# One fused four-layer kernel: activation tables loaded by hand, the variance ahead of the MLP products, another order of the opening, pixels grouped during an MLP

### What is the reference?

```python
# layer 0: depthwise 3x3 convolution, norm, GELU, then a deformable convolution (16 groups, 9 points)
xn = ln(xh, ln1_g, ln1_b)
xproj = xn @ inp_w + inp_b
x1 = jax.nn.gelu(ln(x1, dwln_g, dwln_b), approximate=False)
offset = x1 @ off_w + off_b
m = jax.nn.softmax((x1 @ mask_w + mask_b).reshape(B, H, W, G, P), axis=-1)
core = dcnv3_core(xproj, offset, m)
xh = xh + (core @ out_w + out_b)
h = jax.nn.gelu(ln(xh, ln2_g, ln2_b) @ mlp_w1 + mlp_b1, approximate=False)
xh = xh + (h @ mlp_w2 + mlp_b2)
# layer 1: attention over all 1024 positions of an image
energy = jnp.einsum('bnc,bcm->bnm', q, k) + q @ pos
att = jax.nn.softmax(energy, axis=-1)
out = jnp.einsum('bcn,bmn->bcm', v, att).reshape(Bz, Cc, Ww, Hh)
# layer 2: norm, attention in 8x8 windows plus a 9x9 depthwise convolution of v, norm, MLP
out = (out + gz) @ proj_w.T + proj_b
h = jax.nn.gelu(h @ fc1_w.T + fc1_b, approximate=False) @ fc2_w.T + fc2_b
# layer 3: queries from a norm of x; keys and values from patches of 4x4 and of 8x8 pixels; norm, MLP
xp1 = _patch_embed(x, conv1_w, conv1_b, P1)
xp2 = _patch_embed(x, conv2_w, conv2_b, P2)
h = jax.nn.gelu(h @ w1 + b1, approximate=False) @ w2 + b2
```

### What was edited?

Four things change.

- Every table load of ScalarE is written out (`preload_act_table`), and the one-column activations are gone. The MLP blocks load the table of the next block at their end (Exp after layer 0, Sqrt after layer 2), patch embedding loads Exp at its end; the loads at the start of the MLPs, of the attention blocks and of patch embedding go. In the opening, Gelu is loaded behind `hat_x(0, 0)`.
- In the MLPs the variance of the second half comes ahead of the first product and its spreads right behind it, with two filler matmuls fewer.
- In the opening, VectorE adds the convolution and takes the first distances earlier, ScalarE takes the first exponentials after the squares, and TensorE takes the variances ahead of the offsets of tiles 2 and 3, with five filler matmuls ahead. The comparison with the strip's number is 11 small `tensor_scalar` instead of one `tensor_tensor`. Steps of the softmax sums, one distance and the low weight parts move to other units of the loop.
- GpSimd groups the upper rows of pixels during layer 2's MLP; ScalarE and GpSimd do four groups each instead of eight in patch embedding, and TensorE multiplies 32 of the 64 8x8 taps ahead of the 4x4 embedding.

```diff
--- before.py
+++ after.py
@@ -202,10 +204,6 @@
     def ps(self, name, shape):
         return self.ctx.enter_context(self.nc.psum_tensor(f"{self.tag}_{name}", list(shape), F32))
 
-    def table(self, act, func, of, tag=""):
-
-        act.activation(self.sb(f"table_{func.name}{tag}", [P, 1])[:, :], of, func)
-
     def sem(self, name):
         self.used.append(self.nc.alloc_semaphore(f"{self.tag}_{name}"))
         return self.used[-1]
...
@@ -423,12 +418,11 @@
                 if split is not None:
                     pe.wait_ge(*split)
                 keep_busy(pe, banks[:, 2, :], w1[0], 3)
+                norm.variance(pe, 0)
                 pe.wait_ge(x_low, 1)
                 rise(0, 0)
-                keep_busy(pe, banks[:, 2, :], w1[0], 2)
-                norm.variance(pe, 0)
+                norm.spreads(pe, 0)
                 rise(0, 1)
-                norm.spreads(pe, 0)
                 rise(0, 2)
                 rise(0, 3)
                 pe.wait_ge(x_low, 2)
@@ -446,11 +440,10 @@
                     act.wait_ge(up_ready, n * MT + m + 1)
                     act.activation(hid[:, n, m, :], up[(n * MT + m) % len(up)], ACT.Gelu, bias=column(vecs, b1, m)).then_inc(gelu_done, 1)
 
-                ph.table(act, ACT.Sqrt, const(cst, "ident", 0, 1))
                 norm.square(act, 0)
                 norm.gains(act, 0)
                 norm.root(act, 0)
-                ph.table(act, ACT.Gelu, const(cst, "ident", 0, 1))
+                act.preload_act_table(ACT.Gelu)
                 for m in range(MT):
                     gelu(0, m)
                 for m in range(MT):
@@ -458,6 +451,8 @@
                     if m < MT - 1:
                         act.wait_ge(gelu_done, MT + m + 1)
                         act.activation(hs[0][:, 1, m, :], hid[:, 1, m, :], ACT.Copy).then_inc(hid_high_act, 1)
+                if table is not None:
+                    act.preload_act_table(table)
 
             @block.vector
             def _(dve):
@@ -793,15 +788,16 @@
                 convolve(1, pe_taps[1:2])
                 offsets(range(2))
                 convolve(1, pe_taps[2:])
+                keep_busy(pe, banks[:, 1, 0:2 * P], cst[:, 0:2 * P], 5)
 
                 for n in range(2, PARTS):
                     pe.wait_ge(dw_done, n + 1)
                     pe.wait_ge(biased, n - 1)
                     norm2.centre(pe, n)
-                offsets(range(2, NT // 2))
                 for n in range(2, PARTS):
                     pe.wait_ge(biased, n)
                     norm2.variance(pe, n)
+                offsets(range(2, NT // 2))
                 for n in range(2, PARTS):
                     norm2.spreads(pe, n)
...
@@ -918,11 +913,11 @@
                     norm2.gains(act, n)
                 for n in range(2):
                     norm2.root(act, n)
-                ph.table(act, ACT.Gelu, column(vecs, "L0_dw_b"))
+                act.preload_act_table(ACT.Gelu)
                 for n in range(2):
                     norm2.finish(act, n)
                 lay_out_rows(range(2, NT))
-                ph.table(act, ACT.Exp, idle[:, 0:1])
+                act.preload_act_table(ACT.Exp)
 
                 def size_x(i, piece):
                     d = piece_of_hx(i, piece)
...
@@ -982,17 +981,18 @@
                 for r in range(STRIP):
                     size_y(0, r)
                 hat_y(0)
-                located.exponentials(act, 0)
                 opening()
                 for n in range(2, PARTS):
                     norm2.square(act, n)
-                ph.table(act, ACT.Sqrt, idle[:, 0:1], "_second")
+                located.exponentials(act, 0)
+                act.preload_act_table(ACT.Sqrt)
                 for n in range(2, PARTS):
                     norm2.root(act, n)
                 for n in range(2, PARTS):
                     norm2.gains(act, n)
                 size_x(0, 0)
                 hat_x(0, 0)
+                act.preload_act_table(ACT.Gelu)
                 for n in range(2, PARTS):
                     norm2.finish(act, n)
                 size_x(0, 1)
...
@@ -1133,10 +1132,10 @@
                     dve.tensor_tensor(hx[:, 0, 0:OPENING], points(om, 0, 0, 0, OPENING).unsqueeze(2).broadcast_to([P, OPENING, W]),
                                       const(cst, "iota_x").unsqueeze(1).broadcast_to([P, OPENING, W]), ALU.subtract).then_inc(opening_dx, 1)
 
-                def which_strip(i):
-                    dve.wait_ge(located.k_rounded, part(i))
-                    dve.tensor_tensor(pick[:, i % 2], points(located.strip, i, 0).unsqueeze(2).broadcast_to([P, HPT, NS]),
-                                      const(cst, "iota_s").unsqueeze(1).broadcast_to([P, HPT, NS]), ALU.is_equal).then_inc(pick_ready, 1)
+                def which_strip(i, k):
+                    if k == 0:
+                        dve.wait_ge(located.k_rounded, part(i))
...
+                begin = located.dve_steps(dve, 0)
                 later, row_of_tile, shares_of_tile = located.dve_steps(dve, 1)
-                others = dict(zip((2, 4, 2 * HU + 4, 2 * HU + 5), later))
+                others = dict(zip((6, 8, 2 * HU + 4, 2 * HU + 5), later))
+                others.update(zip((3, 5), begin[6:]))
                 for t in Located.TILES[1]:
                     others[t * TU - HU - 10] = lambda t=t: row_of_tile(t)
                     others[t * TU - HU - 1] = lambda t=t: shares_of_tile(t)
-                others.update((n, lambda m=m: low_weights(m)) for m, n in zip(range(split.count), range(8 * HU + 4, units, HU)))
+                for h, first in enumerate((8 * HU + 1, 8 * HU + 3)):
+                    others.update((n, lambda m=m, h=h: low_weights(m, h)) for m, n in zip(range(split.count), range(first, units, HU)))
 
                 first = len(Located.TILES[0])
                 dve.wait_ge(bias_ready, 2 + first)
                 for n in range(first):
                     places_of(n)
                 dve.wait_ge(om_read, first)
-                begin = located.dve_steps(dve, 0)
                 for step in begin[:4]:
                     step()
                 opening()
+                add_conv(1)
+                distance_x(0, 0)
                 for step in begin[4:6]:
                     step()
-                add_conv(1)
                 add_bias(2)
+                distance_x(0, 1)
+                for n in range(2, PARTS):
+                    norm2.inverse(dve, n)
                 dve.wait_ge(biased, len(projected))
                 dve.memset(vs[0:W, :, :, 0], 0.0).then_inc(edges, 1)
                 dve.memset(vs[P - W:P, :, :, NS - 1], 0.0).then_inc(edges, 1)
-                for piece in range(PIECES):
-                    distance_x(0, piece)
-                for n in range(2, PARTS):
-                    norm2.inverse(dve, n)
                 dve.wait_ge(bias_ready, 2 + NT)
                 for t in range(first, NT // 2):
                     places_of(t)
                 for n in range(2, PARTS):
                     norm2.scale(dve, n)
-                which_strip(0)
-                distance_x(1, 0)
+                for k in range(NS):
+                    which_strip(0, k)
                 for t in range(NT // 2, NT):
...
@@ -1226,12 +1225,15 @@
                         sum_group(i - 1, HG - 1)
                     if u == 2 and i and part(i - 1) == 1:
                         normalize_points(i - 1)
-                    if u == 7 and i + 2 < 2 * BY_COLUMN:
+                    if n == 0:
+                        distance_x(1, 0)
+                    elif u == 7 and i + 2 < 2 * BY_COLUMN:
                         distance_x(i + 2, 0)
                     elif u == 1 and i + 1 < 2 * BY_COLUMN:
                         distance_x(i + 1, 1)
-                    elif u == 6 and i + 1 < 2 * NT:
-                        which_strip(i + 1)
+                    elif u in (4, 5, 6) and i + 1 < 2 * NT:
+                        for k in range((u - 4) * 4, min((u - 3) * 4, NS)):
+                            which_strip(i + 1, k)
                     if n in others:
                         others[n]()
                 sum_group(2 * NT - 1, HG - 1)
...
@@ -1576,7 +1585,6 @@
                     pe.matmul(out[n][m], weight(mats, "L2_qkv_wT", kind * C), xn[:, n * CH:(n + 1) * CH], start=True, stop=True).then_inc(out_ready, 1)
 
                 norm.centre(pe, 0)
-                keep_busy(pe, banks[:, 0, :], idle_w, 3)
                 pe.wait_ge(shifted, 1)
                 project(0, 0)
                 norm.variance(pe, 0)
...
                 for b in range(0, BATCHES, 2):
                     keep_columns(b)
-                    if b == 4:
+                    if b == 2:
+                        act.preload_act_table(ACT.Exp)
+                    elif b == 4:
                         exponentials(0)
                 exponentials(1)
                 for u in range(UNITS):
...
+def pixel_group(x, pixels, y, a, b):
+
```

(81 more changed lines are left out.)

30 lines of the change are left out of this document (9 added, 21 removed).

### What did one profiled run look like?

How to read it: one execution, slowest core, us unless ns; L and a number is a source line. 1 busy time by engine, 2 the same in 40 slices (tenths; PEclk the granted TensorE clock), 3 DMA queues, 4 the chain that set the end, 5 groups by cost and what they waited for, 6 DMA issues and landing times. The chain is left out here.

```text
span 593.3 us, 19848 instructions; the slowest of 8 cores (589.0 to 593.3 us)
## 1 busy us (share of the span) xinstructions
PE 541.8 (91%) x7746; PEld 465.9 (79%) x7746; DVE 433.8 (73%) x642; ACT 411.0 (69%) x732; POOL 331.5 (56%) x199
## 2 busy tenths in 40 slices
PE   8879999899999999999999999898898777898886
PEld 7558888899999998999999999765786555666565
DVE  2987989988787878888879878866662674262645
ACT  5878868878979978979889743464674655363345
POOL 1079989779899798899799796011002322002010
PEclk9979999999999999999999999999999969599999
DMA  8100000000000000000000000180000000090000
GB/s 234 62 0 2 4 2 2 2 3 2 3 4 3 2 2 3 3 2 4 2 2 3 3 2 3 37 177 1 2 1 19 2 4 4 0 347 11 1 2 20
DMA packets 2508, 14.59 MB, mean 25 GB/s; under 512 B 784, under 2 KB 1168, under 8 KB 1936
## 3 DMA queue, kind: packets, MB, share of 16 engines
q1 hardware_dynamic: 2416, 13.31, 7.8%
HBM read 13.04 MB, written 0.26 MB: 22 GB/s over the span
## 5 line engine op out<-in xcount | busy, mean ns | idle before, releaser
L1058 POOL TENSOR_TENSOR l_wgt<-l_hx,l_hy 128x1024 f32<-128x1024 f32 x144 | 292.4, 2063 | 32.6 <-ACT l_hx L941 18.3
L830 PE MATMUL l_banks<-l_vs,l_wgt_t 128*64 128x88 f32 x4608 | 192.0, 241 | 4.4 <-DVE l_picked L1161 4.1
L830 PEld LDWEIGHTS l_banks<-l_vs,l_wgt_t 128*64 128x64 f32 x4608 | 178.6, 137 | 16.8 <-issue 15.8
L966 ACT ACTIVATE l_wgt_t<-l_banks 128x1024 f32<-128x1024 f32 x144 | 145.5, 1029 | 62.6 <-PE l_banks L817 62.4
L1161 DVE TENSOR_TENSOR l_picked<-l_banks,l_pick 128x704 f32<-128x704 f32 x144 | 127.1, 883 | 36.9 <-PE l_banks L830 36.8
L817 PE MATMUL l_banks<-cst,l_wgt 128*128 128x128 f32 x1152 | 142.9, 276 | 3.9 <-ACT l_wgt_t L966 3.6
L817 PEld LDWEIGHTS l_banks<-cst,l_wgt 128*128 128x128 f32 x1152 | 124.6, 141 | 13.8 <-issue 6.6
L1167 DVE TENSOR_REDUCE l_core<-l_picked 128x8 f32<-128x792 f32 x128 | 123.5, 966 | 0.0
L936 ACT ACTIVATE l_hx<-l_om,cst 128x144 f32<-128x144 f32 x192 | 75.2, 523 | 0.0
L207 ACT ACT_TABLE_LOAD x17 | 21.8, 1283 | 21.2 <-PEq L196 5.8
L941 ACT ACTIVATE l_hx<-l_hx 128x1152 f32<-128x1152 f32 x24 | 27.9, 1164 | 0.6
(11 more groups left out here) (423 smaller groups left out, 804.9 us busy)
## 6 DMA issues: line engine op xcount, KB each, us to landing
conv<-in_conv SPq DMA_DIRECT2D x1, 4096.0 KB, 17.6
bands<-in_bands SPq DMA_DIRECT2D x1, 3072.0 KB, 16.7
late<-in_late SPq DMA_DIRECT2D x1, 2496.0 KB, 13.7
conv<-in_conv SPq DMA_DIRECT2D x1, 1024.0 KB, 6.5
x<-in_x SPq DMA_DIRECT2D x2, 256.0 KB, 3.7
cst<-in_cst SPq DMA_DIRECT2D x1, 374.5 KB, 7.6
early<-in_early SPq DMA_DIRECT2D x1, 344.0 KB, 5.0
rows<-in_rows SPq DMA_DIRECT2D x1, 344.0 KB, 5.8
```

Of the source, the lines that this page charges most:

```text
L830: last = pe.matmul(val[n % 2][a:a + MT_COLS, p, 0:SC], wgt_t[:, n % TBUF, p, a:a + MT_COLS], vs[:, g].rearrange("p c k -> p (c k)"), start ...
L966: act.activation(wgt_t[:, n % TBUF], flip[n % 2], ACT.Copy).then_inc(evacuated, 1)
L1058: pool.tensor_tensor(wgt[:, n % WBUF], hx[:, i // 2 % 2, i % 2 * HPT + u * UP:i % 2 * HPT + (u + 1) * UP, :].unsqueeze(2).broadcast_to([P, ...
```

### How long did it take before?

| | before |
|---|---|
| time, median of 2 runs | 592.46 us (592.42 to 592.5) |
| the profiled execution: its own time | 594.86 us |
| the profiled execution: span of its slowest core | 593.3 us (all cores 589.0 to 593.3) |
| granted TensorE clock of that core, mean | 0.973 |
| PE busy | 541.8 us (91%) |
| PE weight loads busy | 465.9 us (79%) |
| DVE busy | 433.8 us (73%) |
| ACT busy | 411.0 us (69%) |
| POOL busy | 331.5 us (56%) |
| L207 ACT table loads | 17, 21.8 us |

### What was expected?

The prediction took TensorE to bound the later sampling loop, with gains only at the edges: 3 + 3 + 1.3 + 0.5 + 1.5 = 9.3 us off 592.46 gives 583.2 us, range 578.5 to 589.5 us.

### Did it help?

New time over old: 1.149, so slower.

The changed kernel takes 682.59 us (median of 11 runs, 679.75 to 689.28), the kernel before 595.0 us (median of its 10 runs; the 592.46 us ahead are the median of two of them). The ratio is 1.149, 95% interval 1.145 to 1.153: 15% slower. The forecast was 583.2 us. Except in these medians and this range, runs in which some cores were granted a clearly lower clock than the others are left out of every comparison of times.

The account below looks back on a forecast made before the run.

Parts of the forecast that it names:

- the later loop should keep its length: Later sampling loop: TensorE, busy 119.83 of 120 us, loses no work to the change, so no change in length.
- counter-case: Early loop and short stages: 11 costlier comparisons and fewer fillers lowering the clock give 605 us; slower by over 2%: 0.02.
- Opening shorter by 3 us: Opening: convolution added earlier and variances ahead of two tiles' offsets shorten the chain to the first hats by 3 us.
- 1 us for each of three MLPs: MLPs: variance matmuls behind two fillers start about a microsecond sooner, 1 us in each of three, 3 us.
- 1.3 us at the start of layer 2: Start of layer 2: a 1.28 us table load between barrier and first projection goes, counted as 1.3 us.
- 0.5 us in patch embedding: Ahead of the pixels: of a 1.28 us table load only 0.5 us counted, since the chain through the norm stays.
- 1.5 us for the other table loads: Remaining table loads: mostly lying in waits for other engines, given 1.5 us together.

### Why was the prediction wrong?

**The main cause.** The kernel became 15% slower because one VectorE comparison per half tile, which is nine units of the loop (a `tensor_tensor` of 128x792, 16 in all) was turned into 11 `tensor_scalar` of 128x72 (176 in all), and about 50 of these on each core began under a running GpSimd multiplication and stood still until it ended. The kernel before with that edit alone took 686.48 us; the changed kernel with that edit alone taken back took 592.85 and 594.97 us; the changed kernel itself takes 682.59 us, the one before 595.0 us (596.25 us beside the first two). The 176 instructions are busy 112.4 us where the 16 took 20.7 us, and the loop between the first and the last product grew from 329.6 to 410.8 us.

**The mechanism.** About 50 of the 176 last up to 2.0 us instead of 0.22 us, and each of these, 408 on the 8 cores, began while GpSimd multiplied and ended 83 to 100 ns after that multiplication. In the loop GpSimd's multiplications follow one another closely, and each small instruction waits for one of them, so that four in a row took 7.47 us, and eleven in the opening 13.03 us. The number of instructions alone is not the cause: with 176 `tensor_reduce` of the same shape in the same places, which leave the comparison itself out, each took at most 0.293 us and the kernel 590.75 to 595.6 us. It takes both, a kind of instruction that waits and many of them: nine or ten of the 16 old comparisons waited too, which is why they took up to 2.55 us on the slowest core instead of 0.97 us. The Trainium skill, "SBUF — State Buffer", section "Who interferes with whom", says that a `tensor_scalar` can enter a mode in which VectorE also uses the SBUF ports it shares with GpSimd, that whoever comes first keeps these for a whole instruction while the other fully blocks, and that a `tensor_reduce` never contends. The traces agree where VectorE comes second: it stands still until 83 to 100 ns behind GpSimd's end, for up to 2.0 us in all, and no reduction is over 0.293 us. The mode and the lock themselves are in no trace; what the runs show is the timing, and that it goes with the kind of instruction.

**How the waits became time.** On one and the same core VectorE had 48.4 us to spare in a loop of 329.6 us, and 81.4 us more work came to it there. The spare time took up none of it: VectorE's idle time was 48.2 us after, and the loop grew by 81.2 us. In the loop the waits come up to four in a row, and TensorE, which needs VectorE's picking of strips, ran dry 15 times for 2.5 to 4.4 us; over the loop it idled 55.5 us where it had idled 5.7. During or right behind these waits its granted clock fell from 2.4 to 1.2 GHz, for 3.4 or 6.8 us each time (0.92 on the mean of the loop, 1.00 before), and the same matmuls were busy 355.3 us where they had been 323.9. Waits of 49.8 us and slower matmuls of 31.4 us make up the 81.2 us. With the 176 reductions, which add 15.0 us of work to VectorE and don't wait, the loop grew by only 4.3 us.

**The steps of the prediction.** It forecast 583.2 us as a gain of 9.3 us at the edges of the loop, between 578.5 and 589.5 us, and gave 0.02 to a loss of over 2%.

- *"Nothing in the change takes work from it there, so the later loop should keep its length."* This is the step that failed: the loop stands in the sum with nothing. It is true that TensorE's work stayed; but the loop was TensorE's only as long as the others kept up, and the sum had no term for the 11 comparisons beside GpSimd. It grew by 81.2 us on one and the same core.
- *The counter-case: the comparisons cost VectorE much more and hold up the loop, 605 us.* The right place, at about a seventh of its size: 12.5 us above the 592.46 of before, where the loss was 87.6 (682.59 less 595.0, the medians of all runs). It named no reason why they should cost so much; the 2 us waits were not seen, although the profile of the kernel before had a sign of them: the single comparison took between 0.966 and 2.545 us for the same work. The counter-case also had fewer filler matmuls lower the clock in the short stages. Of that the changed kernel shows nothing, its six stages behind the loop are all shorter; but with the old comparison put back, patch embedding took 18.6 us on two of 8 cores (16.9 us on the other six, 17.7 us in the kernel before), with TensorE at 1.2 GHz for 3.4 us of it. Eight filler matmuls at its start had given way to taps; that this is the reason is not shown.
- *Opening shorter by 3 us.* The first product does come 3.5 us sooner once the comparison is put back (21.1 to 17.6 us), but the early loop gives it back, since a distance (the first step towards a hat function) moved behind the first unit holds ScalarE 4.90 us, and the third unit's products start 2.7 to 3.6 us later after the first than before: up to the last product the gain is 0.8 us on one core and a loss of 0.5 us on another.
- *1 us for each of three MLPs, since the variance no longer stands behind two fillers.* All three are shorter, by less than forecast: 0.8, 0.3 and 0.6 to 0.7 us, 1.8 us in place of 3.
- *1.3 us at the start of layer 2, 0.5 us in patch embedding, 1.5 us for the other table loads.* The stages became shorter by 1.0 us, by 0.7 to 0.8 us (on the cores without the lower clock) and, for the table loads, by 0.9 us in layer 3's attention. None of these edits was run alone, so the gains are those of whole stages.

Without the comparison, then, the stages behind the loop give 4.3 to 4.4 us of the 6.3 forecast, and opening and loop next to nothing of 3 us. The two times of that kernel were 1.3 and 3.4 us under the one of the kernel before, whose own times lay between 592.42 and 596.15 us in another comparison: the stages show a gain of about 4 us, the times of the whole kernel none that is clear of their spread. In the profiled execution the cores that set the time had started late: the first part of x landed there at 6.7 and 7.3 us (5.8 us on the core of the stages), and the convolution ended 4 to 6 us later than on that core.

### What carries over to other kernels?

Before one VectorE instruction is cut into many, look at what GpSimd does at that time: if its instructions are long and close together, every small `tensor_scalar` can cost one of them, whatever its own size. A line whose longest instruction is several times its shortest for the same shape (0.97 to 2.5 us in the kernel before) tells that such a wait is there; where GpSimd is busy, one larger instruction, or a kind that doesn't wait, is the cheaper form. And don't set waits that come in a row against the idle time of a whole loop: VectorE was busy 85% of the time where TensorE was at 99.9%, and its 48 us of room took up none of 81 us that came in bursts, while it did take up most of 15 us of short instructions that didn't wait.

### What did the runs show of the hardware?

- A `tensor_scalar` of 128x72 float32 from SBUF to SBUF takes 0.21 to 0.22 us by itself and up to 2.0 us under GpSimd's 1.9 us multiplication. A run of them doesn't get through in one go after the first wait: four took 7.47 us while GpSimd did one multiplication in 1.88 us. GpSimd starts its next one between two of them: the 408 that waited did so for 408 different multiplications.
- A `tensor_reduce` over one element, 128x72, took 266 to 293 ns in 176 cases beside the same GpSimd work, without one wait, though 144 of them began under a running multiplication.
- The single `tensor_tensor` of 128x792 with two SBUF inputs waits for GpSimd and holds it up as well. In the kernel before, the 25 multiplications of the slowest core that ran beside one of the 16 took 2.37 us on the mean and up to 2.74 us, where the median of all 144 is 1.92 us. The Trainium skill, "SBUF — State Buffer", section "Who interferes with whom", says that a VectorE instruction with two SBUF inputs contends with a GpSimd instruction that reads SBUF; these durations agree. Beside one of the small `tensor_scalar` the multiplications kept to 1.92 us on the mean.
- When TensorE ran dry for 2.5 to 4.4 us in the loop, its granted clock fell from 2.4 to 1.2 GHz each of 15 times, during the wait or within 1.3 us behind it, and stayed there for 3.4 or 6.8 us.
